# A transformer layer on one core: the setup loads in another order, with the modulation weights in a buffer for all six rows

## The chip, the core and the metric

One NeuronCore of a Trainium2 chip runs one program. TensorE (PE) multiplies matrices, VectorE (DVE) and ScalarE (ACT) work on tiles in SBUF and PSUM, GpSimd (POOL) does elementwise work and indirect transfers, and SyncE (SP) issues most of the plain transfers; 16 DMA engines move the data. The metric is the device time of one execution in microseconds. Three runs of the kernel before took 5844.02 to 5845.66 us, with a median of 5845.16 us.

## The reference

The layer has a sequence mixer and a mixture of experts, both modulated by rows that are computed from a conditioning vector `c`:

```python
mod = (silu(c) @ wmod).reshape(4, 6, 1, 512)          # c: 4 x 512, wmod: 512 x 3072
sa, ca, ga, sb, cb, gb = (mod[:, i] for i in range(6))
ga = (2 * (ga >= 0) - 1) * maximum(abs(ga), 0.25)     # gb likewise
h = layernorm(x) * (1 + ca) + sa                      # x: 4 batches x 2048 tokens x 512
x = x + ga * mixer(h)
h = layernorm(x) * (1 + cb) + sb
x = x + gb * moe(h)
```

`mixer` is a state-space block: an input projection 512 -> 2320, a causal convolution of four taps, a chunked scan over 16 heads with chunks of 128 tokens, a gate, a norm and an output projection. `moe` routes each of 8192 tokens to 8 of 64 experts and adds a shared expert. All is float32.

## The kernel before, in words

The function `mixer` has two blocks, each with one instruction stream per engine; streams meet only through semaphores. A block ends when all five engines have come to its end, so the second block starts with the last of them.

**The first block (lines 229 to 367) is the setup.** SP loads `c_in`, then the first half of the modulation weights `w_mod` (three of the six rows m, 3072 KB, in a buffer that holds three rows), then ten parameters (`loads`, lines 226 to 228; the last and by far the largest is `w_in`, 4640 KB). It then waits until TensorE has used the three rows (`s_pe_set` 3, line 237), loads the other half into the same buffer, then `w_out`, and then fills `list_dram`, a list of token numbers in HBM, with the padding token out of `pad_id` (line 242). When the modulation rows are finished (`s_setup`, line 244) it stores them to `mod_dram` (line 245), waits for that, reads the rows of batches 0 and 1 back, spread over all 128 partitions (`mod`, line 248), and waits for both and for the padding list (lines 250, 251).

Meanwhile TensorE computes the six rows in order (line 320: four matmuls per row, each shown as two in the trace, so 24 for three rows), waiting for each half of `w_mod`. DVE prepares `c_silu`, then waits at line 334 for ACT (which has waited for all of `loads`), scales half of `w_in` (line 340), and then copies the six rows out of PSUM and clamps the two gates (lines 343 to 367). ACT scales the other half of `w_in` (line 306) and, when it has landed, `w_out` (line 310).

**The second block (lines 533 to 1121) is the mixer proper**, a software pipeline over 64 chunks of 128 tokens. SP first loads chunks 0 and 1 of `x` into `xin` (line 537) and the first part of the shared expert's weights into `w_raw` (line 525, by `split_load`), and then goes step by step: it writes zeros to `acc_dram`, loads further `x` and expert weights, and stores results. In each step, DVE starts with the statistics of a chunk of `x` (`bn_stats`, line 961). From there the first chunk goes through POOL (613, 615), ACT (711), POOL (619, 621, which read `mod`), ACT (727), POOL (638, 640), ACT (`xr`, 740), TensorE (transposes, 775), ACT (`xn_t`, 679) to TensorE's first projection (811). On ACT, `split_hi` (line 513, which rounds the part of the expert weights in `w_raw`) stands ahead of line 679 in the same step. The expert weights are split into high and low parts in this way, two parts per step, under the mixer's work.

After the mixer the program clears its semaphores (line 123), builds the expert tables (from line 1124) and runs the experts and the combine stage. `list_dram` is first written by the mixer's routing (line 645) and read after it.

Of the kernel before, what the change touches and what calls it, by code (L numbers as in the profile page):

```python
# [7 lines left out]
I32 = mybir.dt.int32  # L8
U32 = mybir.dt.uint32
ALU = mybir.AluOpType  # L10
# [3 lines left out]
P = 128  # L14
BATCH, SEQ, DM = 4, 2048, 512
# [3 lines left out]
KD = DM // P  # L19
# [5 lines left out]
DIN = 2 * DI + 2 * P + NH  # L25
# [8 lines left out]
LREP = 33  # L34
# [126 lines left out]
def mixer(nc, top, sem, tile, bank, half, env):  # L161
# [5 lines left out]
    mod_dram, x1_dram, h2_dram, list_dram = (env[k] for k in ("mod_dram", "x1_dram", "h2_dram", "list_dram"))  # L167
# [5 lines left out]
    with ExitStack() as ph:  # L173
        def sb(name, shape, dt=FP32):
            return tile(ph, name, shape, dt)

        mod = sb("mod", [P, 2, 5, DM])
        w_in = sb("w_in", [P, KD, DIN])
        w_out = sb("w_out", [P, KI, DM])
        conv_w = sb("conv_w", [P, NE, TAPS])  # L180
        conv_b = sb("conv_b", [P, NE])
        dt_bias = sb("dt_bias", [P, NH])
        a_neg = sb("a_neg", [P, NH])
        d_skip = sb("d_skip", [P, NH])
        norm_w = sb("norm_w", [P, KD])
# [21 lines left out]
        s_pe_set = sem("s_pe_set")  # L207


        with ExitStack() as st:  # L210
            c_in = tile(st, "c_in", [P, KD, BATCH])
            c_tanh = tile(st, "c_tanh", [P, KD, BATCH])
            c_silu = tile(st, "c_silu", [P, KD, BATCH])
            w_mod = tile(st, "w_mod_sb", [P, KD, 3, DM])
            mod_row = tile(st, "mod_row", [BATCH, 6, DM])
            mod_abs = tile(st, "mod_abs", [BATCH, DM])
            mod_sign = tile(st, "mod_sign", [BATCH, DM])
            pad_id = tile(st, "pad_id", [P, P], I32)
            w_mod_dh = w_mod_d.rearrange("p k (a n) -> p k a n", a=2)
            s_wmod = [sem("s_wmod0"), sem("s_wmod1")]  # L220
            s_list = sem("s_list")
            s_row = sem("s_row")
            s_bcast = sem("s_bcast")
            s_cin = sem("s_cin")
            s_wout = sem("s_wout")
            loads = [(conv_w, conv_w_d), (conv_b, conv_b_d), (dt_bias, dt_bias_d),
                     (a_neg, a_log_d), (d_skip, d_skip_d), (norm_w, norm_w_d), (gnorm_w, gnorm_w_d),
                     (w_router, w_router_d), (b_router, b_router_d), (w_in, w_in_d)]
            with nc.Block() as block:
                @block.sync  # L230
                def _(sp):
                    sp.dma_start(c_in[:], c_t).then_inc(s_cin, 16)
                    for a in range(2):
                        if a:
                            for dst, src in loads:
                                sp.dma_start(dst[:], src).then_inc(s_load, 16)
                            sp.wait_ge(s_pe_set, 3)
                        sp.dma_start(w_mod[:].rearrange("p k a n -> p k (a n)"),
                                     w_mod_dh[:, :, a, :]).then_inc(s_wmod[a], 16)
                    sp.dma_start(w_out[:], w_out_d).then_inc(s_wout, 16)  # L240
                    sp.wait_ge(s_iota, 6)
                    sp.dma_start(list_dram.rearrange("(p m j) a -> p m (j a)", p=P, m=LREP),
                                 pad_id[:].unsqueeze(1).to_broadcast([P, LREP, P])).then_inc(s_list, 16)
                    sp.wait_ge(s_setup, 1)
                    sp.dma_start(mod_dram, mod_row[:].rearrange("b m d -> b (m d)")).then_inc(s_row, 16)
                    sp.wait_ge(s_row, 16)
                    for b in range(2):
                        sp.dma_start(mod[:, b, :, :].rearrange("p m d -> p (m d)"),
                                     mod_dram[b:b + 1, 0:5 * DM].broadcast_to([P, 5 * DM])).then_inc(s_bcast, 16)
                    sp.wait_ge(s_bcast, 16 * 2)  # L250
                    sp.wait_ge(s_list, 16)

                @block.gpsimd
                def _(pool):
# [58 lines left out]
                @block.tensor  # L313
                def _(pe):
                    pe.wait_ge(s_mod, 2)
                    for m in range(6):
                        if m % 3 == 0:
                            pe.wait_ge(s_wmod[m // 3], 16)
                        for k in range(KD):
                            last = nc.tensor.matmul(half(m)[0:BATCH, :], c_silu[:, k, :], w_mod[:, k, m % 3, :],  # L320
                                                    start=(k == 0), stop=(k == KD - 1))
                        last.then_inc(s_pe_set, 1)

                @block.vector
                def _(dve):
# [8 lines left out]
                    dve.wait_ge(s_act_set, 4)  # L334
                    nc.vector.tensor_scalar(a_neg[:], a_neg[:], -1.0, None, ALU.mult)

                    nc.vector.tensor_scalar(conv_w[:], conv_w[:], 0.5, None, ALU.mult)
                    nc.vector.tensor_scalar(conv_b[:], conv_b[:], 0.5, None, ALU.mult)
                    for k in range(KD):
                        nc.vector.tensor_scalar(w_in[:, k, DIN // 2:DIN], w_in[:, k, DIN // 2:DIN],  # L340
                                                norm_w[:, k:k + 1], None, ALU.mult)
                    n = 2
                    for m in range(6):
                        dve.wait_ge(s_pe_set, m + 1)
# [20 lines left out]
                            n += 6  # L365
                    dve.wait_ge(s_mod, n)
                    nc.vector.tensor_copy(mod_abs[:, 0:1], mod_row[:, 0, 0:1]).then_inc(s_setup, 1)

        RT = 3 * P
        XGROUPS = 4  # L370
# [2 lines left out]
        SH_A, SC_A, G_A, SH_B, SC_B = range(5)  # L373


        xin = sb("xin", [P, 2, DM])
        st1 = sb("st1", [P, 6])
        mv1 = sb("mv1", [P, 2])
        ve1 = sb("ve1", [P, 1])
# [66 lines left out]
        w_hi = sb("w_hi_m", [P, PARTS, WP], FP32R)  # L446
        pos = sb("pos", [P, 2, TOPK], I32)

        x_in = [sem("x_in0"), sem("x_in1")]
# [26 lines left out]
        def rows_of(dram, chunk):  # L476
            if isinstance(chunk, int):
                return dram[chunk * P:(chunk + 1) * P, :]
            return dram[bass.ds(chunk * P, P), :]

        def group(g):
            return range(3 * g, min(3 * g + 3, NE))
# [1235 lines left out]
```

## Time and profile before

| | |
|---|---|
| median of three runs | 5845.16 us (5844.02 to 5845.66) |
| the profiled execution's own time | 5848.36 us |
| its span, first to last instruction | 5846.6 us |
| TensorE busy in the span | 5613.9 us (96%) |
| mean granted TensorE clock | 0.986 of full |
| first statistics of x (line 961) | at 69.01 us |
| first projection of the mixer (line 811) | at 79.41 us |

The profiled execution took 3.20 us longer than the median of the runs, and 1.76 us longer than its span. Times inside the trace count from the start of the span. A row of the timeline gives the start, the duration, the engine and line, what is written and read, how many instructions are merged into the row, and in brackets how long the engine had been idle before and what released it. SPq and ACTq are transfers issued by SP and ACT; their duration is that of the issue alone.

### The profile page before, as it was taken

What the parts mean: (1) busy time and instruction counts of PE and PEld (TensorE: products, weight loads), DVE (VectorE), ACT (ScalarE), POOL (GpSimd) and SP (SyncE); (2) the same over time, 40 slices, a digit from 0 to 9 for tenths busy, and PEclk for the clock granted to TensorE, in tenths of its full rate; (3) what the DMA queues carried; (4) which work ended last, traced back from release to release, by engine and by line L of the source; (5) the groups of instructions that cost most, each with busy time, mean ns of one, the idle gap of its engine ahead of it and who ended that gap; (6) DMA issues with size and microseconds to landing.
All of it is one profiled execution on the core that took longest, in us unless ns stands there. A gap on an engine that the chain in (4) does not pass through costs nothing.

```text
span 5846.6 us, 109797 instructions
## 1 busy us (share of the span) xinstructions
PE 5613.9 (96%) x28797; PEld 4286.0 (73%) x28798; DVE 3597.2 (62%) x10033; ACT 2627.2 (45%) x5588; POOL 3535.2 (60%) x2980
## 2 busy tenths in 40 slices
PE   5999999999999999994999999999999999999999
PEld 3666666666666666663888888887888888888887
DVE  4889888888898898883444444443444444444454
ACT  3555555555555555551333333333333333333322
POOL 2667667667676676673555555554555555555587
PEclk8999999999999999996999999999999999999999
DMA  5443444444444444343688788778678778878687
GB/s 203 163 149 144 162 155 152 154 143 163 158 145 165 147 146 160 145 151 133 138 225 222 183 202 224 164 177 238 138 182 203 160 161 218 208 199 201 132 277 248
DMA packets 340193, 1028.38 MB, mean 176 GB/s; under 512 B 57109, under 2 KB 61461, under 8 KB 339173
## 3 DMA queue, kind: packets, MB, share of 16 engines
q1 hardware_dynamic: 194232, 703.53, 32.9%
q0 software_dynamic: 145568, 321.56, 28.1%
q8 instruction: 118, 1.93, 0.1%
q14 instruction: 131, 1.07, 0.1%
q10 hardware_dynamic: 144, 0.29, 0.0%
HBM read 580.45 MB, written 444.74 MB: 175 GB/s over the span
## 4 chain that ended last, share of the span: by engine, by line
PE 52%; DMA 1%; POOL 0%; issue 0%; DVE 0%; SPq 0%; ACT 0%; POOLq 0%; ACTq 0%
PE bank L1244 45%; PE bank L1379 4%; PE bank L1386 2%; PE bank L1573 0%; PE bank L1582 0%; DMA w_lo<-lo_dram 0%; POOL acc_c L1555 0%; DMA h_c<-h_dram 0%; DMA lst_i<-list_dram,row 0%; DMA xg_e<-h_dram,ids 0%; POOL o_c L1559 0%; POOL acc_c L1546 0%; DMA acc_dram<-y_e,ids 0%; POOL lst_i L1172 0%; SPq L1531 0%
## 5 line engine op out<-in xcount | busy, mean ns | idle before, releaser
L1360 POOL DMA_INDIRECT acc_dram<-y_e,ids x576 | 910.4, 1580 | 1113.1 <-ACT y_e L1432 789.1
L1244 PE MATMUL bank<-w_hi,x_hi 128*128 (+1 forms) x2560 | 1056.1, 413 | 1.7 <-DVE x_lo L1647 1.2
L1244 PE MATMUL bank<-w_hi,x_lo 128*128 (+1 forms) x2560 | 1000.8, 391 | 0.0
L1244 PE MATMUL bank<-w_lo,x_hi 128*128 (+1 forms) x2560 | 1000.7, 391 | 0.0
L1450 DVE TENSOR_TENSOR h_lo<-bank,h_hi 128x256 fp32r<-128x256 f32 x576 | 243.8, 423 | 763.9 <-ACT h_hi L1421 763.7
L1432 ACT ACTIVATE y_e<-bank,xg_e 128x512 f32<-128x512 f32 x576 | 396.4, 688 | 698.4 <-PE bank L1244 698.4
L645 POOL DMA_INDIRECT list_dram<-tok_id,pos x512 | 594.9, 1162 | 156.0 <-issue 154.8
L1352 POOL DMA_INDIRECT xg_e<-h_dram,ids x576 | 571.0, 991 | 193.9 <-issue 174.9
L1426 ACT ACTIVATE th_f<-bank 128x256 f32<-128x256 f32 x576 | 221.3, 384 | 1011.2 <-PE bank L1244 1011.2
L811 PEld LDWEIGHTS bank<-xn_t,w_in 128*128 128x128 f32 x5120 | 587.8, 190 | 67.0 <-ACT btok L687 65.4
L811 PE MATMUL bank<-xn_t,w_in 128*128 128x131 f32 x5120 | 605.4, 276 | 14.8 <-ACT btok L687 14.1
L1459 DVE SCALAR_TENSOR_TENSOR hs_f<-th_f,bank 128x256 f32<-128x256 f32 x576 | 242.7, 421 | 600.1 <-ACT th_f L1426 599.8
L1244 PEld LDWEIGHTS bank<-w_hi,x_lo 128*128 128x128 f32 x2560 | 481.3, 188 | 103.5
L1244 PEld LDWEIGHTS bank<-w_hi,x_hi 128*128 128x128 f32 x2560 | 482.8, 189 | 83.4 <-DVE x_lo L1647 1.4
L1244 PEld LDWEIGHTS bank<-w_lo,x_hi 128*128 128x128 f32 x2560 | 484.1, 189 | 79.1
L982 DVE SCALAR_TENSOR_TENSOR acc<-bank,conv_w,acc 128x128 f32<-128x128 f32 x1920 | 505.7, 341 | 8.5 <-ACT acc L701 8.4
L1244 PE MATMUL bank<-w_hi,h_hi 128*128 (+1 forms) x1280 | 499.5, 390 | 2.2 <-DVE h_lo L1450 1.3
L1244 PE MATMUL bank<-w_hi,h_lo 128*128 (+1 forms) x1280 | 500.0, 391 | 0.0
L1244 PE MATMUL bank<-w_lo,h_hi 128*128 (+1 forms) x1280 | 498.1, 389 | 0.0
L888 PE MATMUL bank<-w_out,y_t 128*128 128x512 f32 x1024 | 452.4, 595 | 1.2 <-ACT y_t L751 1.2
L860 PE MATMUL bank<-w_in,xn_t 128*128 128x512 f32 x1024 | 450.0, 592 | 0.9 <-DVE acc L982 0.9
L1455 DVE TENSOR_TENSOR x_lo<-bank,x_hi 128x512 fp32r<-128x512 f32 x576 | 392.1, 681 | 8.7 <-ACT x_hi L1416 8.7
(247 smaller groups left out, 10448.6 us busy)
## 6 DMA issues: line engine op xcount, KB each, us to landing
hi_dram<-w_hi_m SPq DMA_DIRECT2D x130, 768.0 KB, 3.3
lo_dram<-w_raw SPq DMA_DIRECT2D x130, 768.0 KB, 4.8
w_hi<-hi_dram SPq DMA_DIRECT2D x130, 768.0 KB, 7.4
w_lo<-lo_dram SPq DMA_DIRECT2D x130, 768.0 KB, 10.2
w_raw<-in_w_experts_dram SPq DMA_DIRECT2D x128, 768.0 KB, 5.0
acc_dram<-zeros SPq DMA_DIRECT2D x130, 256.0 KB, 2.8
acc_c<-acc_dram SPq DMA_DIRECT2D x128, 256.0 KB, 3.5
h_dram<-h SPq DMA_DIRECT2D x64, 288.0 KB, 4.1
```

Source lines behind the costliest of these rows:

```text
L645: pool.indirect_dma_start(list_dram, bass.IndirectOffsetOnAxis(ap=pos[:, p, k:k + 1], axis=0), tok_id[:, p:p + 1], None).then_inc(list_st[ ...
L811: last = nc.tensor.matmul(raw_of(i), w_in[:, k, m:m + P], xn_t[:, k, :], start=(k == 0), stop=(k == KD - 1))
L860: last = nc.tensor.matmul(half(j), xn_t[:, k, OLD:], w_in[:, k, j * 512:(j + 1) * 512], start=(k == 0), stop=(k == KD - 1))
L888: last = nc.tensor.matmul(half(7), y_t[:, i, :], w_out[:, i, :], start=(i == 0), stop=(i == KI - 1))
L982: last = stt(out=acc[:, i, :], in0=raw_of(i)[:, k:k + P], scalar=conv_w[:, i, k:k + 1], in1=acc[:, i, :], op0=ALU.mult, op1=ALU.add)
L1244: last = nc.tensor.matmul(acc, a, b, start=(i == 0), stop=(i == len(terms) - 1))
L1352: pool.indirect_dma_start(xg[:, r, :], None, h2_dram, bass.IndirectOffsetOnAxis(ap=ids[:, r:r + 1], axis=0)).then_inc(g_in[r], 16)
L1360: pool.indirect_dma_start(acc_dram[r % NACC], bass.IndirectOffsetOnAxis(ap=ids[:, r:r + 1], axis=0), y[:, r % YSLOTS, :], None, compute_op ...
L1432: nc.scalar.activation(y[:, r % YSLOTS, :], half(6 + r % 2), ACT.Copy, scale=xg_flat[:, bass.ds(e + (r * ROW + DM), 1)]).then_inc(S["y_sb" ...
L1450: nc.vector.tensor_tensor(h_lo[:, r, :], half(4 + r)[:, 0:KF * P], h_hi[:, r, :].bitcast(FP32), ALU.subtract).then_inc(S["hT_lo"], 1)
L1455: nc.vector.tensor_tensor(x_lo[:, r, :], half(r), x_hi[:, r, :].bitcast(FP32), ALU.subtract).then_inc(S["xT_lo"], 1)
L1459: nc.vector.scalar_tensor_tensor(out=hs[:, r, :], in0=th[:, r, :], scalar=1.0, in1=half(2 + r)[:, 0:FF], op0=ALU.add, op1=ALU.mult).then_i ...
```

## The change

The six modulation rows get a buffer for all of them, laid out row by row, and are loaded as six transfers of 1024 KB, each with a semaphore of its own; the wait on TensorE between the halves is gone. SP's order becomes: `c_in`, rows 0 and 1, the nine small parameters, rows 2 to 5, `w_in`, `x` chunks 0 and 1, `w_out`, the modulation store and its read-back for batches 0 and 1, and last the padding list. At the end of the first block SP waits only for batch 0's rows. In the second block it issues the first `split_load`, then waits for batch 1's rows and for the list, and goes on as before. DVE's work on `a_neg`, `conv_w`, `conv_b` and half of `w_in` moves behind the modulation rows. The tiles `xin` and `pad_id` are now allocated ahead of the setup's own tiles; `pad_id` keeps its 512 bytes per partition through the mixer. Five more semaphores are in use.

```diff
+        xin = sb("xin", [P, 2, DM])
+        pad_id = sb("pad_id", [P, P], I32)
+        x_in = [sem("x_in0"), sem("x_in1")]
+        s_list = sem("s_list")
+        s_bcast = [sem("s_bcast0"), sem("s_bcast1")]
...
-            w_mod = tile(st, "w_mod_sb", [P, KD, 3, DM])
+            w_mod = tile(st, "w_mod_sb", [P, 6, KD, DM])
...
-            pad_id = tile(st, "pad_id", [P, P], I32)
-            w_mod_dh = w_mod_d.rearrange("p k (a n) -> p k a n", a=2)
-            s_wmod = [sem("s_wmod0"), sem("s_wmod1")]
+            s_wmod = [sem(f"s_wmod{m}") for m in range(6)]
...
                     sp.dma_start(c_in[:], c_t).then_inc(s_cin, 16)
-                    for a in range(2):
-                        if a:
-                            for dst, src in loads:
-                                sp.dma_start(dst[:], src).then_inc(s_load, 16)
-                            sp.wait_ge(s_pe_set, 3)
-                        sp.dma_start(w_mod[:].rearrange("p k a n -> p k (a n)"),
-                                     w_mod_dh[:, :, a, :]).then_inc(s_wmod[a], 16)
+                    for m in range(2):
+                        sp.dma_start(w_mod[:, m, :, :], w_mod_d[:, :, m * DM:(m + 1) * DM]).then_inc(s_wmod[m], 16)
+                    for dst, src in loads[:-1]:
+                        sp.dma_start(dst[:], src).then_inc(s_load, 16)
+                    for m in range(2, 6):
+                        sp.dma_start(w_mod[:, m, :, :], w_mod_d[:, :, m * DM:(m + 1) * DM]).then_inc(s_wmod[m], 16)
+                    for dst, src in loads[-1:]:
+                        sp.dma_start(dst[:], src).then_inc(s_load, 16)
+                    for e in range(2):
+                        sp.dma_start(xin[:, e, :], rows_of(x, e)).then_inc(x_in[e], 16)
                     sp.dma_start(w_out[:], w_out_d).then_inc(s_wout, 16)
-                    sp.wait_ge(s_iota, 6)
-                    sp.dma_start(list_dram..., pad_id...).then_inc(s_list, 16)
                     sp.wait_ge(s_setup, 1)
                     sp.dma_start(mod_dram, mod_row...).then_inc(s_row, 16)
                     sp.wait_ge(s_row, 16)
                     for b in range(2):
-                        sp.dma_start(mod[:, b, ...], mod_dram[b:b + 1, ...]).then_inc(s_bcast, 16)
-                    sp.wait_ge(s_bcast, 16 * 2)
-                    sp.wait_ge(s_list, 16)
+                        sp.dma_start(mod[:, b, ...], mod_dram[b:b + 1, ...]).then_inc(s_bcast[b], 16)
+                    sp.wait_ge(s_iota, 6)
+                    sp.dma_start(list_dram..., pad_id...).then_inc(s_list, 16)
+                    sp.wait_ge(s_bcast[0], 16)
...
                     for m in range(6):
-                        if m % 3 == 0:
-                            pe.wait_ge(s_wmod[m // 3], 16)
+                        pe.wait_ge(s_wmod[m], 16)
                         for k in range(KD):
-                            last = nc.tensor.matmul(half(m)[0:BATCH, :], c_silu[:, k, :], w_mod[:, k, m % 3, :],
+                            last = nc.tensor.matmul(half(m)[0:BATCH, :], c_silu[:, k, :], w_mod[:, m, k, :],
...
             def _(sp):
-                for e in range(2):
-                    sp.dma_start(xin[:, e, :], rows_of(x, e)).then_inc(x_in[e], 16)
                 split_load(sp, 0, 0)
+                sp.wait_ge(s_bcast[1], 16)
+                sp.wait_ge(s_list, 16)
```

On DVE the eight lines from `dve.wait_ge(s_act_set, 4)` to the scaling of `w_in` move, unchanged, from ahead of the loop over the six rows to behind it.

## Rows read from the trace of the kernel before

**Rows 1.** The page's busy table: us, share of the span.
```profile
PE 5613.9 (96%) x28797; PEld 4286.0 (73%) x28798; DVE 3597.2 (62%) x10033; ACT 2627.2 (45%) x5588; POOL 3535.2 (60%) x2980
```

**Rows 2.** Stretches of the mixer: us, busy by engine, granted clock, DMA share, GB/s.
```profile
104.00:114.00 10.00, 6.59 (x16) 3.60 (x15) 4.32 (x9) 7.01 (x20) 1.90 (x1) 0.50 0.67 239
...
2200.00:2235.00 35.00, 33.91 (x199) 24.47 (x198) 32.55 (x98) 17.97 (x35) 27.34 (x23) 1.00 0.44 156
```

**Rows 3.** What SP waited for in the first 70 us: total, times, longest.
```profile
SPq L245 <- DVE mod_abs L367: 25.5, 1, 25.5
SPq L238 <- PE bank L320: 16.0, 1, 16.0
SPq L229 <- DMA mod<-mod_dram: 8.6, 1, 8.6
```

**Rows 4.** Timeline of the setup.
```profile
5.90 3.26 SPq L236 DMA_DIRECT2D w_router<-in_w_router_dram  x1
...
12.83 13.29 PE L320 MATMUL bank<-w_mod_sb,c_silu 128*4 128x512 f32 x24 [12.83 <-DMA w_mod_sb<-in_w_mod_dram]
...
25.25 0.17 DVE L335 TENSOR_SCALAR a_neg<-a_neg 128x16 f32<-128x16 f32 x1 [19.73 <-ACT gnorm_w L303]
25.25 4.72 ACT L306 ACTIVATE w_in<-w_in,norm_w 128x1160 f32<-128x1160 f32 x4
...
25.50 3.02 DVE L340 TENSOR_SCALAR w_in<-w_in,norm_w 128x1160 f32<-128x1160 f32 x4
...
36.74 13.29 PE L320 MATMUL bank<-w_mod_sb,c_silu 128*4 128x512 f32 x24 [10.61 <-DMA w_mod_sb<-in_w_mod_dram]
37.55 0.13 PEld L320 LDWEIGHTS bank<-w_mod_sb,c_silu 128*4 128x4 f32 x1 [0.72 <-issue]
...
42.12 5.01 ACT L310 ACTIVATE w_out<-w_out,gnorm_w 128x512 f32<-128x512 f32 x8 [12.14 <-DMA w_out<-in_w_out_dram]
...
43.00 0.09 PEld L320 LDWEIGHTS bank<-w_mod_sb,c_silu 128*4 128x4 f32 x1 [0.34 <-issue]
...
53.49 0.33 SPq L245 DMA_DIRECT2D mod_dram<-mod_row  x1
56.53 0.81 SPq L248 DMA_DIRECT2D mod<-mod_dram  x2
66.46 0.81 SPq L537 DMA_DIRECT2D xin<-in_x_dram  x2
...
69.01 0.69 DVE L961 BATCH_NORM_STATS2 st<-xin 128x6 f32<-128x512 f32 x1 [15.54 <-DMA xin<-in_x_dram]
```

**Rows 5.** Transfers issued in the first 70 us: count, KB each, us to landing.
```profile
list_dram<-pad_id SPq DMA_DIRECT2D x1, 2112.0 KB, 21.0
...
conv_w<-in_conv_w_dram SPq DMA_DIRECT2D x1, 20.0 KB, 10.9
```

**Rows 6.** Stretches of the setup, columns as in Rows 2.
```profile
2.00:4.00 2.00, 0.00 (x0) 0.00 (x0) 0.00 (x0) 0.55 (x1) 1.75 (x6) 1.00 0.64 127
...
4.00:12.00 8.00, 0.00 (x0) 0.00 (x0) 0.49 (x2) 0.95 (x2) 2.08 (x13) 1.00 1.01 400
...
12.00:24.00 12.00, 11.17 (x20) 2.01 (x21) 0.00 (x0) 0.00 (x0) 0.00 (x0) 1.00 1.04 413
...
38.00:40.00 2.00, 2.00 (x3) 0.26 (x2) 0.00 (x0) 0.00 (x0) 0.00 (x0) 0.50 1.12 393
44.00:46.00 2.00, 2.00 (x7) 0.35 (x4) 0.00 (x0) 2.00 (x5) 0.00 (x0) 1.00 1.15 348
```

**Rows 7.** The tile mod: its two transfers, from issue to landing.
```profile
DMA to landing us min/median/max: 6.5/7.8/9.1
```

**Rows 8.** Timeline of the mixer's first chunk.
```profile
77.41 1.46 ACT L513 CAST w_hi_m<-w_raw 128x1536 fp32r<-128x1536 f32 x1
...
79.41 11.20 PE L811 MATMUL bank<-xn_t,w_in 128*128 128x131 f32 x80 [0.73 <-ACT xn_t L679]
```

**Rows 9.** Timeline between mixer and expert tables, where semaphores are cleared.
```profile
2729.58 0.19 POOL L1164 IOTA nbase<- 128x64 f32 x1 [15.19 <-POOLq L124]
```

More of the change, by code:

```diff
@@ L207, in mixer, with rows_of @@
         s_pe_set = sem("s_pe_set")
+        def rows_of(dram, chunk):
+            if isinstance(chunk, int):
+                return dram[chunk * P:(chunk + 1) * P, :]
+            return dram[bass.ds(chunk * P, P), :]
+        xin = sb("xin", [P, 2, DM])
[3 more added lines that the diff above has]
+        s_bcast = [sem("s_bcast0"), sem("s_bcast1")]
         with ExitStack() as st:
@@ L217, in mixer @@
             mod_sign = tile(st, "mod_sign", [BATCH, DM])
-            pad_id = tile(st, "pad_id", [P, P], I32)
-            w_mod_dh = w_mod_d.rearrange("p k (a n) -> p k a n", a=2)
-            s_wmod = [sem("s_wmod0"), sem("s_wmod1")]
-            s_list = sem("s_list")
+            s_wmod = [sem(f"s_wmod{m}") for m in range(6)]
             s_row = sem("s_row")
-            s_bcast = sem("s_bcast")
             s_cin = sem("s_cin")
@@ L232, in _ @@
                     sp.dma_start(c_in[:], c_t).then_inc(s_cin, 16)
-                    for a in range(2):
-                        if a:
-                            for dst, src in loads:
-                                sp.dma_start(dst[:], src).then_inc(s_load, 16)
-                            sp.wait_ge(s_pe_set, 3)
-                        sp.dma_start(w_mod[:].rearrange("p k a n -> p k (a n)"),
-                                     w_mod_dh[:, :, a, :]).then_inc(s_wmod[a], 16)
+                    for m in range(2):
[8 more added lines that the diff above has]
+                        sp.dma_start(xin[:, e, :], rows_of(x, e)).then_inc(x_in[e], 16)
                     sp.dma_start(w_out[:], w_out_d).then_inc(s_wout, 16)
-                    sp.wait_ge(s_iota, 6)
-                    sp.dma_start(list_dram.rearrange("(p m j) a -> p m (j a)", p=P, m=LREP),
-                                 pad_id[:].unsqueeze(1).to_broadcast([P, LREP, P])).then_inc(s_list, 16)
                     sp.wait_ge(s_setup, 1)
@@ L248, in _ @@
                         sp.dma_start(mod[:, b, :, :].rearrange("p m d -> p (m d)"),
-                                     mod_dram[b:b + 1, 0:5 * DM].broadcast_to([P, 5 * DM])).then_inc(s_bcast, 16)
-                    sp.wait_ge(s_bcast, 16 * 2)
-                    sp.wait_ge(s_list, 16)
+                                     mod_dram[b:b + 1, 0:5 * DM].broadcast_to([P, 5 * DM])).then_inc(s_bcast[b], 16)
+                    sp.wait_ge(s_iota, 6)
+                    sp.dma_start(list_dram.rearrange("(p m j) a -> p m (j a)", p=P, m=LREP),
+                                 pad_id[:].unsqueeze(1).to_broadcast([P, LREP, P])).then_inc(s_list, 16)
+                    sp.wait_ge(s_bcast[0], 16)
                 @block.gpsimd
@@ L333, in _ @@
                     nc.vector.tensor_scalar(c_silu[:], c_silu[:], 0.5, None, ALU.mult).then_inc(s_mod, 1)
[L334 to L341, printed above, removed]
                     n = 2
@@ L367, in _ @@
                     nc.vector.tensor_copy(mod_abs[:, 0:1], mod_row[:, 0, 0:1]).then_inc(s_setup, 1)
+                    dve.wait_ge(s_act_set, 4)
+                    nc.vector.tensor_scalar(a_neg[:], a_neg[:], -1.0, None, ALU.mult)
+                    nc.vector.tensor_scalar(conv_w[:], conv_w[:], 0.5, None, ALU.mult)
+                    nc.vector.tensor_scalar(conv_b[:], conv_b[:], 0.5, None, ALU.mult)
+                    for k in range(KD):
+                        nc.vector.tensor_scalar(w_in[:, k, DIN // 2:DIN], w_in[:, k, DIN // 2:DIN],
+                                                norm_w[:, k:k + 1], None, ALU.mult)
         RT = 3 * P
@@ L373, in mixer @@
         SH_A, SC_A, G_A, SH_B, SC_B = range(5)
-        xin = sb("xin", [P, 2, DM])
         st1 = sb("st1", [P, 6])
@@ L447, in mixer @@
         pos = sb("pos", [P, 2, TOPK], I32)
-        x_in = [sem("x_in0"), sem("x_in1")]
         x1_st = [sem("x1_st0"), sem("x1_st1")]
@@ L474, in col @@
             return t[:, bass.ds(chunk, 1)]
[L476 to L479, printed above, removed]
         def group(g):
```

## The prediction

> **What bounds the kernel now.** I read the page first. TensorE is busy for 96% of the span [rows 1], and a stretch from the middle of the mixer shows it busy for 33.9 of 35 us [rows 2]. The mixer is a chain of equal steps paced by TensorE, and what follows it is paced by TensorE or by transfers that start after it. Nothing in either refers to a clock on the wall: if the first chunk starts some microseconds earlier, all the rest should end that much earlier. So the whole question is when the first projection (line 811, at 79.41 us [rows 8]) can start.
>
> For that I read the setup backward from there. The first statistics (line 961) start at 69.01 and waited for `xin`, which SP issued at 66.46 [rows 4]. SP was late because of the three waits that its own list of waits shows: 16.0 us until TensorE had freed the weight buffer, 25.5 us until DVE had finished the modulation rows, and 8.6 us at the block's end for the read-back [rows 3]. The reader should see in the timeline that the two bursts of TensorE, at 12.83 and 36.74, are equal (13.29 us each), and that the second waited 10.61 us for its weights [rows 4]. The chain is: half the weights, three rows, the other half (behind nothing but the freed buffer), three rows, DVE, store, read-back, `xin`.
>
> **TensorE's part.** A row needs a sixth of the weights. The first half, 3.1 MB at 400 GB/s [rows 6], was used from 12.83; the first row is 1.05 MB, so it lands some 5.2 us earlier (2.1 MB at 400 GB/s), at about 7.6 us. The rows then follow one another on TensorE without a gap, as long as each lands in time: a row takes 3.4 us at full clock (8 matmuls, 0.43 us apart, which is 0.09 busy and 0.34 idle of the weight loads [rows 4]) and 1.05 MB takes 2.6 us. In the second burst the loads stand 0.85 us apart at first (0.13 and 0.72 [rows 4]), while the granted clock is 0.50, which is the lower of the two levels, 1.2 GHz; at 1.00 (2.4 GHz) they stand 0.43 apart [rows 4, 6]. TensorE had been idle between the bursts. Seven matmuls of a burst are slow, which costs 7 x 0.42 = 3.0 us, and the second burst would no longer pay it: two bursts of 13.29 less 3.0 make 23.6 us. TensorE ends at 31.2 where it ended at 50.03. DVE's work on the last gate and the issue of the store took 3.46 us behind it (50.03 to 53.49 [rows 4]), so the store can be issued at 34.7. DVE would no longer stand before line 335, where it waited for `w_in` [rows 4].
>
> **The transfer queue becomes the bound.** All of SP's transfers now stand in one queue ahead of that store. `conv_w` with its 20 KB took 10.9 us to land [rows 5], and the weights ahead of it were used from 12.83 [rows 4]: the queue is served in order. Bytes ahead of the store: 6.29 MB of modulation weights, 4.75 `w_in`, 0.52 `x`, 2.10 `w_out`, 0.5 of the rest, together 14.2 MB, of which 0.25 are moved by 4.0 us (127 GB/s for 2 us [rows 6]). The unknown is the rate of the modulation weights, whose runs shrink from 6 KB to 2 KB. The trace brackets it: 400 GB/s with 6 KB runs, and 348 GB/s with the 512-byte runs of the padding list, which alone was moving from 44 us on, when `w_out` had landed [rows 4, 6]. I take 390, nearer to the upper row, since 2 KB is four times 512 bytes: 16.1 us, and the other 7.6 MB at the 413 GB/s of `w_in` [rows 6] take 18.5. The queue is empty at 38.6 us; the bounds of the rate make it 38.2 and 40.6. The issue of `w_router` held SP for 3.26 us [rows 4]; if rows 0 and 1 drain meanwhile, the queue stands still for up to 2 us more.
>
> The Trainium skill speaks against so fine a cut: its page "DMA: Bandwidth & Descriptors", section "Bandwidth", gives a 1 MB transfer 341 GB/s where one of 16 MB reaches 425. By that figure the six rows would take 18.4 us, 2.3 more than I take, and the gain below would be 16.0; no row of this trace has a lone 1 MB load to compare.
>
> So the store, though issued at 34.7, moves at 38.6. It took 3.04 us from issue to SP's next issue (53.49 to 56.53 [rows 4]); 0.6 us of that is the issue and its start, which now lie before, so SP issues the read-backs at 41.0. Before, that was 56.53: **15.5 us gained**, and TensorE has 4 us to spare.
>
> **The end of the block.** SP waits for batch 0 alone, 6.5 us from issue to landing where the last took 9.1 [rows 7], plus 0.4 us to the next block (56.96 + 9.1 = 66.06 to 66.46 [rows 4]). `xin` has long landed, so the 2.55 us from 66.46 to 69.01 shrink to about 0.1. The statistics start at 48.0, **21.0 earlier**. Do other engines end the block? `w_in` lands at about 33 (38.6 less the 6.3 us of `x` and `w_out`, and landing); behind it come ACT's scaling of it (4.72 us) and DVE's moved work (25.25 to 28.52), done by 38. ACT's 5.01 us for `w_out` [rows 4], landed at about 39.4, end at 44.4. The read-back at 47.5 covers them by 3 us; were it gone, ACT would end the block. The moved `x` loads are 1.3 us of the queue, counted above.
>
> **What is late next.** The padding list is now issued behind the read-backs. Batch 1's rows land at 41.4 + 9.1 = 50.5, and the list, 2.16 MB at 348 GB/s, takes 6.2 us behind them: 56.7. Behind SP's wait for it stand the zeros of `acc_dram`, the second `split_load` and the stores, none of which anyone needs so early. But the first `split_load` is behind the list in the transfer queue: 0.79 MB at 400 GB/s, landing at 58.7. ACT's line 513 waits for it, and would otherwise start at 77.41 - 21.0 = 56.4; line 679 and with it TensorE's line 811 stand behind line 513 on ACT [rows 8]. That gives back **2.3 us**. If the list took the whole 21.0 us of its row from issue to landing [rows 5], it would land at 62.9, `w_raw` at 64.9, and 8.5 us would be given back; but there it had the weights and `w_out` ahead of it, so I take the first value.
>
> **Small terms.** Five more semaphores are cleared at the end of the mixer: POOL stands 15.19 us between its last list write and the tables [rows 9], for 109 semaphores, barriers and the last landings. If all of it were clearing, five would cost 0.7 us; I take **0.4**. The granted clock falls to 0.50 once more, from 104 to 114 us, with TensorE busy for 6.59 of 10 us [rows 2]. Whether that stretch stays, goes or comes twice depends on how the start-up falls; up to 3.3 us either way, taken at zero.
>
> **Sum.** 21.0 - 2.3 - 0.4 = 18.3 us. The span goes from 5846.6 to 5828.3, the profiled execution from 5848.36 to 5830.1, and the median of the runs, 3.2 below that, from 5845.16 to 5826.9 us. A change within 0.2% (11.7 us) can't be told from none here.
>
> **Rivals.**
> *The list eats it.* Its slow row with a slow queue (40.6, and 2 us standing still): 18.3 - 6.2 - 4.0 = 8 us, 5837, no change. The mean of 348 GB/s while it moves alone speaks against it. 0.05.
> *The rows land together.* If the engines mixed the queued rows, TensorE would start near 20 us, end near 44, and the read-backs would be issued at 50 instead of 41: a gain of 9 us, 5836, no change. `conv_w` behind the weights [rows 5] speaks against it. 0.03.
> *More.* If the store did not queue behind `w_out`, the read-backs would start at 37.5 and ACT would end the block at 44.4; the list still follows `w_out`, and the first `split_load` lands about 3.5 us earlier: gain 22, 5823; with the slow stretch of the clock gone, 25, 5820. Beyond that, 0.04.
> *The other side: a lasting price.* `pad_id` stays through the mixer, and every tile behind it lies 512 bytes further on. If that made a step longer, by tiles of two engines meeting more often, 64 steps would have to lose 18.3 / 64 = 0.29 us each to cancel the gain; twice that makes 5863. TensorE fills 33.9 of 35 us [rows 2], so it would have to hit an operation that TensorE waits for. No row speaks for it. 0.04.
>
> **Numbers.** The forecast, with gains from 11 to 25 us, has 0.84. Its range, 5820 to 5834, takes in the list's slow row alone (18.3 - 6.2 = 12.1), the slow queue alone (14.3), the clock's 3.3 either way, the larger gain of the third rival, and about 1 us by which runs differ (5844.02 to 5845.66). Faster: 0.84 + 0.04 = 0.88; same: 0.05 + 0.03 = 0.08; slower 0.04.
>
> **What would show it.** In the profile after: TensorE's rows as one burst of about 23.6 us from 7.6, with loads 0.43 apart after the first seven; the store issued near 34.7 and the read-backs near 41; line 961 near 48; line 513 started by `w_raw`, near 58.7, and line 811 near 61; the stretch 33.9 of 35 unchanged. It is wrong if read-backs follow the store by 3 us, if the list lands past 60, or if line 811 starts 18 us earlier and the end doesn't follow.

## The result: 5825.27 us, 0.3% less

Eight runs of the changed kernel have a median of 5825.27 us (5823.25 to 5828.56); eight of the kernel before, on the same chip, 5843.89 us (5840.68 to 5845.66). The ratio is 0.9969, with a 95% interval from 0.9961 to 0.9978: 18.6 us less by the medians, where 18.3 were forecast, and 5825.27 us where 5826.9 were. The whole interval lies beyond the 0.2% that were set as the bound of "no change".

The profiled execution took 5825.49 us, with a span of 5823.7 us. The lines that answer to [rows 4] and [rows 8], from the timeline of the setup in the changed kernel (line numbers are one higher than before in the mixer, more in the setup):

```profile
7.22 22.08 PE L328 MATMUL bank<-w_mod_sb,c_silu 128*4 128x512 f32 x48 [7.22 <-DMA w_mod_sb<-in_w_mod_dram]
...
32.76 0.33 SPq L252 DMA_DIRECT2D mod_dram<-mod_row  x1
...
39.75 5.00 ACT L319 ACTIVATE w_out<-w_out,gnorm_w 128x512 f32<-128x512 f32 x8 [0.98 <-DMA w_out<-in_w_out_dram]
40.22 0.81 SPq L255 DMA_DIRECT2D mod<-mod_dram  x2
41.07 0.59 SPq L258 DMA_DIRECT2D list_dram<-pad_id  x1
47.15 5.84 SPq L526 DMA_DIRECT2D w_raw<-in_w_shared_dram  x1
47.18 0.69 DVE L962 BATCH_NORM_STATS2 st<-xin 128x6 f32<-128x512 f32 x1 [9.87 <-PEq L236]
...
58.00 1.47 ACT L514 CAST w_hi_m<-w_raw 128x1536 fp32r<-128x1536 f32 x1 [2.32 <-DMA w_raw<-in_w_shared_dram]
...
60.01 11.44 PE L812 MATMUL bank<-xn_t,w_in 128*128 128x131 f32 x80 [3.16 <-ACT xn_t L680]
```

TensorE's two bursts have become one, without a gap. The store is issued at 32.76, and `w_out` has landed at 39.75, when ACT starts on it; SP gets to the read-backs only at 40.22, half a microsecond behind that. The statistics no longer wait for `xin` but for the end of the block (the bracket names the semaphore at which all engines meet). And ACT's rounding at 58.00 waits 2.32 us for `w_raw`, which before came in time [rows 8]. The first projection, behind ACT's `xn_t`, starts at 60.01.

What SP waited for in the first 70 us of the changed kernel (total, times, longest), which answers to [rows 3]:

```profile
SPq L252 <- DVE mod_abs L367: 16.9, 1, 16.9
SPq L255 <- DMA mod_dram<-mod_row: 7.1, 1, 7.1
SPq L236 <- DMA mod<-mod_dram: 5.1, 1, 5.1
...
SPq L539 <- DMA list_dram<-pad_id: 3.1, 1, 3.1
```

The 16.0 us for TensorE are gone, the 25.5 for DVE are 16.9, the 8.6 at the block's end 5.1. The wait for the 48 KB store has grown: from the store's issue to SP's next one it is 7.46 us, where it was 3.04 [rows 4], because the store now stands behind `w_out` in the transfer queue. The list is now waited for in the second block, for 3.1 us, and no engine's work hangs on that wait.

Stretches of the changed kernel, columns as in [rows 2]:

```profile
4.00:12.00 8.00, 4.78 (x9) 0.89 (x10) 0.35 (x2) 0.93 (x2) 2.12 (x13) 1.00 1.05 338
12.00:24.00 12.00, 12.00 (x30) 2.42 (x29) 5.15 (x9) 0.00 (x0) 0.00 (x0) 1.00 1.09 417
...
85.00:95.00 10.00, 6.34 (x13) 3.22 (x14) 4.20 (x9) 6.94 (x20) 1.90 (x1) 0.50 0.68 242
...
2200.00:2235.00 35.00, 33.90 (x164) 21.59 (x164) 30.66 (x87) 19.48 (x39) 24.12 (x22) 1.00 0.38 138
```

The last row has TensorE busy for 33.90 of 35 us, where it was 33.91 before [rows 2]: the mixer's step is unchanged. The stretch at granted clock 0.50 is still there, 19 us earlier.

Where the time came from, by places that both traces have (us from the start of the span; the gated output is the row of line 1109, one step ahead of the residual add):

| | before | after | earlier by |
|---|---|---|---|
| first statistics | 69.01 | 47.18 | 21.8 |
| first projection | 79.41 | 60.01 | 19.4 |
| first gated output of the mixer | 148.97 | 129.95 | 19.0 |
| last gated output of the mixer | 2685.98 | 2667.13 | 18.9 |
| tables (`nbase`) | 2729.58 | 2710.63 | 19.0 |
| first gather of the experts | 2750.88 | 2732.10 | 18.8 |
| end of the span | 5846.6 | 5823.7 | 22.9 |

The gain is complete at the first projection and is carried through 2.6 ms to within 0.6 us. The further 4 us of this pair of traces came in the experts, which the change doesn't touch. From first gather to end they take 3095.7 us before, 3091.6 after, and 3092.5 (e2) and 3097.6 (e1) in two of the kernels below, whose expert code is the same: two profiles differ by this much without any change there.

### The profile page after: what moved, and what is told of

The parts are those of the page before. It is cut to its first block, busy times and chain, and to the rows that moved or that the text cites. A ratio compares the mean times of both kernels' runs of the same rounds, so it can differ in the third digit from the quotient of the medians.

```text
span 5823.7 us, 109801 instructions
## 1 busy us (share of the span) xinstructions
PE 5606.8 (96%) x28797; PEld 4287.1 (74%) x28798; DVE 3598.9 (62%) x10033; ACT 2627.3 (45%) x5588; POOL 3533.2 (61%) x2980
## 4 chain that ended last, share of the span: by engine, by line
PE 52%; DMA 1%; POOL 0%; issue 0%; DVE 0%; SPq 0%; ACT 0%; POOLq 0%; ACTq 0%
PE bank L1245 45%; PE bank L1380 4%; PE bank L1387 2%; PE bank L1574 0%; DMA w_lo<-lo_dram 0%; PE bank L1583 0%; POOL acc_c L1556 0%; DMA lst_i<-list_dram,row 0%; DMA xg_e<-h_dram,ids 0%; POOL o_c L1560 0%; POOL acc_c L1547 0%; POOL lst_i L1173 0%; SPq L1327 0%; PE bank L1236 0%; POOLq L131 0%
```

## The experiments

Ten kernels were run in three groups; the kernel before had medians of 5842.56 (27 runs), 5843.14 (20 runs) and 5846.2 us (9 runs) in them. e3 is the kernel before with one part of the change; the others are the changed kernel with a part undone or moved, and e8 is that kernel again. "Projection" is the start of the first projection in the profile. It tells changes apart that the times do not: two executions of the changed kernel agree in it to 0.04 us (60.01, and 60.05 in e8). e7 and e10, one kernel as well, differ by 1.2 us; there TensorE's burst is on the path, and it took 22.46 and 23.61 us.

| kernel | median us | ratio to before | interval | projection |
|---|---|---|---|---|
| e1: all awaited in the first block | 5834.62 | 0.9984 | 0.9974 to 0.9993 | 66.83 |
| e2: first expert weights ahead of the list | 5823.31 | 0.9965 | 0.9953 to 0.9978 | 57.19 |
| e3: before, with the buffer for six rows alone | 5840.0 | 0.9994 | 0.9985 to 1.0004 | 74.48 |
| e4: DVE's work in its old place | 5833.31 | 0.9983 | 0.9974 to 0.9993 | 68.92 |
| e5: first `x` rows loaded in the second block | 5829.68 | 0.9978 | 0.9969 to 0.9987 | 65.72 |
| e6: both batches' rows awaited | 5825.35 | 0.997 | 0.9959 to 0.9981 | 60.83 |
| e7: `w_out`, batch 1 and list later | 5820.51 | 0.9961 | 0.9948 to 0.9975 | 52.75 |
| e8: the changed kernel again | 5825.16 | 0.997 | 0.9959 to 0.9981 | 60.05 |
| e9: e7, list awaited by GpSimd | 5822.76 | 0.9959 | 0.9945 to 0.9972 | 53.39 |
| e10: e7 again | 5823.02 | 0.9959 | 0.9946 to 0.9973 | 53.96 |

**e3, the buffer alone.** The kernel before, with room for six rows and without the wait on TensorE; the order of everything else is the old one.

```diff
-            w_mod = tile(st, "w_mod_sb", [P, KD, 3, DM])
+            w_mod = tile(st, "w_mod_sb", [P, KD, 2, 3 * DM])
...
-                            sp.wait_ge(s_pe_set, 3)
-                        sp.dma_start(w_mod[:].rearrange("p k a n -> p k (a n)"),
+                        sp.dma_start(w_mod[:, :, a, :],
...
```

> The kernel before with the buffer for six rows alone: the second half of the modulation weights no longer waits for TensorE, but stands behind w_in in SP's queue, and all else is as before. Theory (a place in the transfer queue sets when it lands): the second half lands near 32, TensorE's second burst starts there instead of 36.74, and store and first projection come 4.7 us earlier, up to 7.7 if the clock stays up in the shorter gap; about 5838. Rival (the wait for the buffer was the cost, and without it the second burst follows the first): 10.6 us or more, 5833 or less.

The timeline of e3:

```profile
12.66 12.23 PE L319 MATMUL bank<-w_mod_sb,c_silu 128*4 128x512 f32 x24 [12.66 <-DMA w_mod_sb<-in_w_mod_dram]
...
32.45 12.58 PE L319 MATMUL bank<-w_mod_sb,c_silu 128*4 128x512 f32 x24 [7.55 <-DMA w_mod_sb<-in_w_mod_dram]
```

The second half of the weights still comes 7.55 us late, because `w_in` and the other parameters stand ahead of it; before it was 10.61 [rows 4]. The projection comes 4.9 us earlier than before. So the larger buffer by itself brings a quarter of the 19.4 us; the rest needs the other parts of the change. In the time alone, e3 can't be told from the kernel before: its interval takes in 1.

**e4, DVE's work in its old place.** The eight lines from `dve.wait_ge(s_act_set, 4)` go back ahead of the loop over the rows; all else is as changed.

```diff
+                    dve.wait_ge(s_act_set, 4)
+                    nc.vector.tensor_scalar(a_neg[:], a_neg[:], -1.0, None, ALU.mult)
...
                     n = 2
                     for m in range(6):
                         dve.wait_ge(s_pe_set, m + 1)
...
-                    dve.wait_ge(s_act_set, 4)
-                    nc.vector.tensor_scalar(a_neg[:], a_neg[:], -1.0, None, ALU.mult)
```

> The changed kernel with VectorE's wait for ACT and its scaling of w_in back ahead of the six modulation rows. Theory (VectorE, held for w_in, becomes the last ahead of the store): VectorE starts the rows near 37.3, ends near 46.2 (32.7), the read-backs are issued near 49.3 (40.22), the first projection near 69.1 (60.01), time 9.1 us over the changed kernel, about 5834.4. Rival (the transfer queue holds the store anyway, so VectorE's place costs nothing): 5825.3.

The timeline of e4:

```profile
33.98 0.17 DVE L343 TENSOR_SCALAR a_neg<-a_neg 128x16 f32<-128x16 f32 x1 [28.62 <-ACT gnorm_w L312]
...
46.12 0.33 SPq L252 DMA_DIRECT2D mod_dram<-mod_row  x1
49.14 0.81 SPq L255 DMA_DIRECT2D mod<-mod_dram  x2
...
66.91 1.47 ACT L514 CAST w_hi_m<-w_raw 128x1536 fp32r<-128x1536 f32 x1 [2.30 <-DMA w_raw<-in_w_shared_dram]
68.92 12.05 PE L812 MATMUL bank<-xn_t,w_in 128*128 128x131 f32 x80 [3.14 <-ACT xn_t L680]
```

TensorE's burst is as early as in the changed kernel (7.08), but DVE sits until `w_in` has landed, and everything comes 8.9 us later. Now that `w_in` is last among the weights, leaving the wait where it was would have eaten nearly half of the gain at the projection, and half of it in the time (9.25 us less than before are left). This run also shows what the store takes when the queue is empty: 3.02 us to SP's next issue, against 7.46 us in the changed kernel (32.76 to 40.22).

**e1 and e2, the list.** e1 awaits batch 1 and the list in the first block, as the kernel before did. e2 moves the list's issue behind the first `split_load`.

```diff
 (e1)
                     sp.wait_ge(s_bcast[0], 16)
+                    sp.wait_ge(s_bcast[1], 16)
+                    sp.wait_ge(s_list, 16)
...
                 split_load(sp, 0, 0)
-                sp.wait_ge(s_bcast[1], 16)
-                sp.wait_ge(s_list, 16)
 (e2)
-                    sp.wait_ge(s_iota, 6)
-                    sp.dma_start(list_dram..., pad_id...).then_inc(s_list, 16)
                     sp.wait_ge(s_bcast[0], 16)
...
                 split_load(sp, 0, 0)
+                sp.wait_ge(s_iota, 6)
+                sp.dma_start(list_dram..., pad_id...).then_inc(s_list, 16)
```

> The changed kernel, but SP again waits for batch 1's rows and the padding list at the end of the first block. Theory (the first chunk's start sets the end): the list lands near 56.2 us, the second block starts 0.4 later, the statistics of x near 56.6 (47.18 in the changed kernel), the first split_load is no longer late, the first projection near 67.1 (60.01), time 7.1 us over the changed kernel, about 5832.4. Rival (the waits at the block's end were off the path): no difference, 5825.3.

> The changed kernel, but the padding list is issued behind the first split_load instead of ahead of it. Theory (the list's place in the transfer queue holds ACT's first split_hi for 2.3 us): split_hi starts near 55.7 (58.00), the first projection near 57.7 (60.01), time 2.3 us less, about 5823.0. Rival (what stands behind SP's wait for the list, now some 2.5 us later, takes the place of it: the second split_load or the stores hold a later step): the first projection starts 2.3 us earlier and the time doesn't follow, 5825.3.

The timeline of e1, and then that of e2:

```profile
34.14 0.33 SPq L252 DMA_DIRECT2D mod_dram<-mod_row  x1
...
40.00 0.81 SPq L255 DMA_DIRECT2D mod<-mod_dram  x2
...
56.43 0.69 DVE L962 BATCH_NORM_STATS2 st<-xin 128x6 f32<-128x512 f32 x1 [19.06 <-PEq L236]
...
66.83 11.15 PE L812 MATMUL bank<-xn_t,w_in 128*128 128x131 f32 x80 [0.73 <-ACT xn_t L680]
```

```profile
33.91 0.33 SPq L252 DMA_DIRECT2D mod_dram<-mod_row  x1
...
39.89 0.81 SPq L255 DMA_DIRECT2D mod<-mod_dram  x2
46.75 0.34 SPq L523 DMA_DIRECT2D w_raw<-in_w_shared_dram  x1
...
55.20 1.46 ACT L511 CAST w_hi_m<-w_raw 128x1536 fp32r<-128x1536 f32 x1
57.19 10.77 PE L812 MATMUL bank<-xn_t,w_in 128*128 128x131 f32 x80 [0.73 <-ACT xn_t L680]
```

Behind the read-backs, the list lands at about 56.4 (e1's block ends with it), where 56.7 was worked out. The projection of e1 is 6.8 us later than the changed kernel's, where 7.1 were expected; its time lost more, 10.7 us, each against the kernel before beside it. With the list behind it, `w_raw` no longer holds ACT (no bracket at 55.20) and the projection of e2 starts 2.8 us earlier than in the changed kernel, 0.4 of which are there before the wait; the end's 0.7 us less (19.25 under the kernel before, against 18.6) can't be told from none. Both runs show something else: the store was issued 1.38 (e1) and 1.15 us (e2) later than in the changed kernel, and the read-backs came at 40.00 and 39.89 all the same. Only the transfer queue is left to set them.

**e5, the x rows.** The first two chunks of `x` are loaded at the start of the second block again.

```diff
-                    for e in range(2):
-                        sp.dma_start(xin[:, e, :], rows_of(x, e)).then_inc(x_in[e], 16)
                     sp.dma_start(w_out[:], w_out_d).then_inc(s_wout, 16)
...
             def _(sp):
+                for e in range(2):
+                    sp.dma_start(xin[:, e, :], rows_of(x, e)).then_inc(x_in[e], 16)
                 split_load(sp, 0, 0)
```

> The changed kernel, but the first two chunks of x are loaded at the start of the second block again, ahead of the first split_load. Theory (a place in the transfer queue): x now stands behind the padding list and lands near 57, the statistics start near 57.3 (47.18), split_hi near 65.8, the first projection near 67.8 (60.01), time 7.8 us over the changed kernel, about 5833. Rival (the price of the prediction's sum, 2.55 us for a load on an empty queue): 2.5 us more, 5828.

The timeline of e5:

```profile
38.79 0.81 SPq L253 DMA_DIRECT2D mod<-mod_dram  x2
...
45.81 6.30 SPq L536 DMA_DIRECT2D xin<-in_x_dram  x2
...
55.32 0.69 DVE L962 BATCH_NORM_STATS2 st<-xin 128x6 f32<-128x512 f32 x1 [18.15 <-DMA xin<-in_x_dram]
...
65.72 10.68 PE L812 MATMUL bank<-xn_t,w_in 128*128 128x131 f32 x80 [0.73 <-ACT xn_t L680]
```

The projection is 5.7 us later than in the changed kernel, between the two expectations. The mechanism is the first one's: `xin` now stands behind the list, and its 9.5 us from issue to use replace the 2.55 of before. Its size missed two things, both in rows: without `x` the queue is 1.4 us shorter (read-backs at 38.79), and the time that ACT had waited for `w_raw` covers another 2.3 us of the delay.

**e6, batch 0 alone.** Both batches' rows are awaited in the first block; the list isn't.

```diff
                     sp.wait_ge(s_bcast[0], 16)
+                    sp.wait_ge(s_bcast[1], 16)
...
-                sp.wait_ge(s_bcast[1], 16)
                 sp.wait_ge(s_list, 16)
```

> The changed kernel, but batch 1's rows are awaited at the end of the first block as well (the padding list is not). Theory (ACT's split_hi is held by the first split_load behind the list, so some 2.3 us of the block's end are free): the statistics start 2.7 us later, near 49.9, split_hi near 58.4 (58.00), the first projection near 60.4 (60.01), time 0.4 us more, which no measurement of the time can show, only the trace. Rival (each microsecond at the block's end counts in full, as in the prediction's sum): the first projection near 62.8, time 2.8 us more, 5828.

The timeline of e6:

```profile
50.40 2.67 SPq L527 DMA_DIRECT2D w_raw<-in_w_shared_dram  x1
50.43 0.69 DVE L962 BATCH_NORM_STATS2 st<-xin 128x6 f32<-128x512 f32 x1 [13.06 <-PEq L236]
...
58.84 1.46 ACT L515 CAST w_hi_m<-w_raw 128x1536 fp32r<-128x1536 f32 x1
60.83 11.29 PE L812 MATMUL bank<-xn_t,w_in 128*128 128x131 f32 x80 [0.73 <-ACT xn_t L680]
```

The statistics start 3.25 us later and the projection 0.8: the rest falls into the wait for `w_raw`, which is gone from ACT's row. As long as the list stands ahead of `w_raw`, awaiting one batch instead of two is worth 0.8 us.

**e7, e9 and e10: what else stood ahead.** If the queue ahead of the store is the bound, then shortening it must move the read-backs. In e7 `w_out` (2 MB), batch 1's rows and the list are issued in the second block behind the first `split_load`, ACT scales `w_out` behind the first `xn_t`, and TensorE awaits that before its first output projection. e9 moves one wait more. The edits, shortened:

```diff
 (e7, SP; all of it leaves the first block)
                 split_load(sp, 0, 0)
+                sp.dma_start(w_out[:], w_out_d).then_inc(s_wout, 16)
+                sp.dma_start(mod[:, 1, ...], mod_dram[1:2, ...]).then_inc(s_bcast[1], 16)
+                sp.wait_ge(s_iota, 6)
+                sp.dma_start(list_dram..., pad_id...).then_inc(s_list, 16)
                 sp.wait_ge(s_bcast[1], 16)
                 sp.wait_ge(s_list, 16)
 (e9, against e7: SP's wait for the list goes to GpSimd, ahead of its first write into it)
-                sp.wait_ge(s_list, 16)
...
+                        if q == 0:
+                            pool.wait_ge(s_list, 16)
```

> The changed kernel with w_out, batch 1's rows and the padding list loaded in the second block behind the first split_load, and ACT's scaling of w_out behind its first copy of xn_t, where ACT stands idle; TensorE waits for it ahead of its first output projection. Theory (the queue in front of the modulation store and the list in front of split_load are what is left): the queue is empty near 33.7, the read-backs are issued near 36.6 (40.22), the statistics start near 43.6 (47.18), split_hi near 52.0 (58.00), the first projection near 54.0 (60.01), time 6 us less, about 5819. Rival (the list, now landing near 60, and SP's steps behind it hold a later step of the mixer): the first projection comes 6 us earlier, and less than half of it is left at the end.

> The changed kernel once more, beside the others on the same chip. Every theory: about 18 us less than the kernel before; the profile shows how far the stage after the first projection differs between two executions of one kernel (the first profile's end was 22.9 us earlier, its first projection 19.4).

> This is the kernel of e7_w_out_later with one wait moved: SP no longer waits for the padding list; GpSimd waits for it ahead of its first indirect write into the list. In e7, SP stood still from 43.65 to 63.11 us, issued the zeros and the second split_load only then, and the first part of the routed experts' weights (line 518) at 73.65, so that ACT's split_hi at 78.00 waited 3.38 us for them. Theory (that wait is what ate part of e7's gain): SP goes on at about 52 us, when batch 1's rows have landed, the loads are issued some 10 us earlier, ACT's second rounding does not wait, and the lm activations behind it start when dta is there, at about 77.4 instead of 79.4: the end comes 1.5 to 2 us earlier than e7's, about 5818.8 us in the median. Rival (the transfers stand behind the list's in their queue whatever SP does, or ACT is held by the second split_load, which now comes earlier and competes): the wait stays above 2 us and the time stays within 0.7 us of e7's.

> The kernel of e7_w_out_later again, beside e9 on the same chip: 5820.5 us by its first timing, some 22.6 us under the kernel before. Both theories expect the same here; it is the base for e9.

The timeline of e7 from the store to the second stage of the first chunk:

```profile
32.95 0.33 SPq L251 DMA_DIRECT2D mod_dram<-mod_row  x1
...
36.05 0.34 SPq L254 DMA_DIRECT2D mod<-mod_dram  x1
...
42.35 0.69 DVE L967 BATCH_NORM_STATS2 st<-xin 128x6 f32<-128x512 f32 x1 [5.00 <-PEq L236]
...
52.75 11.93 PE L815 MATMUL bank<-xn_t,w_in 128*128 128x131 f32 x80 [0.73 <-ACT xn_t L678]
...
63.11 1.00 SPq L542 DMA_DIRECT2D acc_dram<-zeros  x2
...
73.65 0.34 SPq L518 DMA_DIRECT2D w_raw<-in_w_experts_dram  x1
77.37 0.17 DVE L1089 TENSOR_TENSOR dta<-dt,a_neg 128x16 f32<-128x16 f32 x1
78.00 1.47 ACT L506 CAST w_hi_m<-w_raw 128x1536 fp32r<-128x1536 f32 x1 [3.38 <-DMA w_raw<-in_w_experts_dram]
79.38 2.73 ACT L668 ACTIVATE lm<-tri,dta 128x128 f32<-128x128 f32 x9
```

e8 repeats the changed kernel (18.0 us under the kernel before, 18.6 the first time) and is the base here. In e7 the store is issued when it was in the changed kernel, and SP goes on 3.10 us later, as in e4: the queue was empty. The projection starts 7.3 us earlier than in e8. The first gated output is only 5.8 us earlier (124.32 against 130.15). Part of what is missing is in the last lines: SP stood 18.6 us at the list, so the next expert weights were issued at 73.65, ACT waited 3.38 us for them, and the `lm` behind that on ACT started 2.0 us after the `dta` that it needs. From the end of the first projection to the first gated output it is 59.6 us, against 58.6 in e8. The end is 4.65 us earlier by the medians; the two profiled executions end 7.3 us apart (5816.1 and 5823.4), but that of e7 is the fastest of its five runs. So a loss behind the first gated output is not shown.

The timeline of e9 and that of e10 at the same place:

```profile
56.56 3.49 SPq L541 DMA_DIRECT2D acc_dram<-zeros  x2
...
70.67 0.34 SPq L518 DMA_DIRECT2D w_raw<-in_w_experts_dram  x1
...
75.46 1.47 ACT L506 CAST w_hi_m<-w_raw 128x1536 fp32r<-128x1536 f32 x1
78.52 4.78 ACT L669 ACTIVATE lm<-tri,dta 128x128 f32<-128x128 f32 x16 [1.59 <-DVE dta L1090]
```

```profile
75.33 0.34 SPq L518 DMA_DIRECT2D w_raw<-in_w_experts_dram  x1
...
79.82 1.48 ACT L506 CAST w_hi_m<-w_raw 128x1536 fp32r<-128x1536 f32 x1 [3.96 <-DMA w_raw<-in_w_experts_dram]
81.20 3.02 ACT L668 ACTIVATE lm<-tri,dta 128x128 f32<-128x128 f32 x10
```

With the wait on GpSimd, SP went on at 56.56, not at 52 as expected: it still stood 11.6 us at batch 1's rows, which come behind `w_out`. That was early enough, for ACT's rounding waits for nothing, and `lm` starts with `dta`. From the end of the first projection to the first gated output it is 58.9 us, where e7 has 59.6 and e10 61.6: the mechanism is the expected one, and it is worth 0.7 to 2.7 us up to there. The output itself comes at 124.53 in e9, at 126.45 in e10 and at 124.32 in e7: the first projection, which lasted 12.23, 10.87 and 11.93 us, hides it. The time doesn't show it either: 5822.76 and 5823.02 us, with all runs of both between 5819.5 and 5824.3, can't be told apart; a step of 2 us is below what five runs show. Nor do the medians of e7 and e10, the same kernel, agree better than 2.5 us. What can be said is that e7, e9 and e10 lie 22.6 to 23.4 us under the kernel before that ran beside them, the changed kernel 18.0 and 18.6; the intervals overlap.

## Why the prediction was right, step by step

**The bound.** Right. Nothing behind the first projection is tied to a clock on the wall: 19.4 us there, 18.8 at the experts. The lasting price of a shifted tile has no trace: from first to last gated output 2537.0 us before and 2537.2 after.

**TensorE's part.** It started at 7.22 (7.6 predicted) and ran as one burst of 22.08 us (23.6), so the store came at 32.76 instead of 34.7. The mis-sized term is the count of slow weight loads. The timeline of the changed kernel's weight loads:

```profile
9.73 0.13 PEld L328 LDWEIGHTS bank<-w_mod_sb,c_silu 128*4 128x4 f32 x1 [0.72 <-issue]
10.25 0.09 PEld L328 LDWEIGHTS bank<-w_mod_sb,c_silu 128*4 128x4 f32 x1 [0.39 <-issue]
10.68 0.09 PEld L328 LDWEIGHTS bank<-w_mod_sb,c_silu 128*4 128x4 f32 x1 [0.34 <-issue]
```

Three stand 0.85 us behind the one before (the row at 9.73 is the last) and a fourth 0.52, where the sum took over seven from the second burst of before. In e1 and e10 six do and a seventh is late too, and their bursts take 23.49 and 23.61. TensorE had some 4 us to spare (on an empty queue, a store at 37.2 would have brought the read-backs at 40.22; it was issued at 32.76), so neither count changes anything here, as e1 and e2 show.

**The transfer queue.** Right, and the step that carries the forecast. `w_out` was worked out to land at 39.4 and ACT started on it at 39.75; the read-backs were to be issued at 41.0 and came at 40.22. In the changed kernel, e1, e2, e6 and e8 the store was issued between 32.76 and 34.14, and the read-backs came at 39.89 to 40.28. When the queue was made shorter (e5 by 0.5 MB, e7 by 2 MB), they came at 38.79 and 36.05. The rate taken for the rows, 390 GB/s, was good: rows 2 and 5 landed at 14.5 and 22.6 us (6.6 and 12.2 behind their issues at 7.88 and 10.4), so three rows of 1.05 MB took 8.1 us, 388 GB/s. Three other terms were off, and they cancel in part. From 4 to 12 us, with the nine small parameters among the rows, the DMA moved 338 GB/s without standing still (a share of 1.05), and the last row landed at 22.6, where the terms of the sum give about 21.5. `w_in`, `x` and `w_out` behind it, 7.4 MB, took 17.1 us, 430 GB/s where 413 were counted, 0.7 us less. And SP issued the read-backs 0.47 us after ACT had started on `w_out`, where 1.6 us were counted from its landing. To that extent it is luck that the read-backs came within 0.8 us of the forecast.

The figure of 341 GB/s that the Trainium skill gives for a transfer of 1 MB ("DMA: Bandwidth & Descriptors", section "Bandwidth") was measured, by the section's heading, on transfers issued from GpSimd. As an estimate from it, the read-backs would have come at 43.3. For rows that follow one another in SP's queue the trace does not agree: they moved at 388 GB/s.

**The end of the block.** Statistics at 47.18, where 48.0 were predicted; 21.8 us earlier instead of 21.0. Batch 0 alone, `x` in time and DVE's move were taken together there. Undone one by one they are worth 0.8 (with e6), 5.7 (e5) and 8.9 us (e4) at the first projection; they don't add, since each changes what the others wait for. The prediction priced the wait for `xin` at the 2.55 us of before; behind the list it would have cost 5.7.

**What is late next.** Right: line 514 waited 2.32 us for `w_raw`, where 2.3 were worked out. That is closer than its parts: `w_raw` came 0.7 us earlier than predicted, and so did ACT. e2 takes the wait away and gets the projection at 57.19.

**Small terms.** The five semaphores' 0.4 us can't be seen: from the last gated output to the tables it is 43.6 us before, 43.5 after, and 40.5 to 43.8 in the ten kernels, with 41.8 in e3, which has the old number. The slow stretch of the clock neither went nor doubled: it stands at 85 to 95 us with TensorE busy for 6.34 of 10, as at 104 to 114 before, so zero was the right value. At the projection the terms sum to 18.7, and 19.4 were measured. The medians show 0.8 less than that at the end, where 0.4 were counted for semaphores that don't show. So it is partly luck that 18.6 us came so close to the 18.3 of the forecast.

**What stays open.** In the ten kernels the end gained less than the first projection did, by 0.2 (e5) to 4.6 us (e1) against the median of the kernel before beside it. The profiles alone scatter as much: from the start of the first projection to the end of the span they have 5760.7 (e2) to 5768.8 us (e9), with 5763.7 in the changed kernel and 5763.4 in e8. Two parts of that can be read. The first projection lasts 10.7 to 12.2 us, by how long the granted clock stays at 0.50 in it (the stretch from 4 to 6 us into it has 0.50 in e9, 0.87 in the changed kernel and 1.00 in e5). From its end to the first gated output it is 58.1 to 58.9 us in the kernel before and in all others but e7 and e10, where ACT waited for expert weights. The rest, up to some 6 us behind the first gated output, was not settled.

## What to carry to other kernels

In a setup that loads megabytes, write down the queue's order with bytes and due times: an early issue gains nothing while a small store, whose return others wait for, stands behind 2 MB that nobody needs yet. After each move, look for what the next wait hides in: awaiting less (one batch of two) was worth 0.8 us here because another transfer held the same chain. And a wait belongs on the engine that needs it: SP's wait for the list held up loads that had nothing to do with the list, though what moving it was worth (e9) was too small to be seen in the time.

## What the runs showed of the hardware

- An issue can take long because transfers of the same queue stand ahead of it: the issue of `w_raw` took 5.84 us in the changed kernel, right behind the list of 2.1 MB, and 0.34 us in e2, where it stood ahead of the list. In e6 it began 3.25 us later and took 2.67: in the changed kernel, e4, e6 and e8 it ended 11.9 to 12.0 us after the list's issue began, whenever it began itself. In e5, the two `xin` issues took 6.30 us at the same place.
- Loads of 1 MB that followed one another in SP's queue moved at 388 GB/s (three of them in 8.1 us, from landing to landing); from 4 to 12 us, with nine small loads among them, it was 338 GB/s.
- A store of 48 KB took 3.02 to 3.10 us to SP's next issue on an empty queue (e4, e7) and 7.46 us behind `w_out`.
- The same burst of 48 matmuls took from 22.08 to 23.61 us, by how many of its first loads stood 0.85 us apart (three in the changed kernel, six in e10), though the granted clock from 6 to 14 us is shown as 1.00 in both.
